# TensorE's order in a fused graph-network kernel: two transposes and the distance products move between convolution taps

**Trace summary.** One profiled execution on the slowest core, in us unless ns is written; L12 is line 12 of the kernel. 1 busy time (PEld: TensorE's weight loads), 2 busy tenths in 40 slices (PEclk: granted clock), 3 DMA queues, 4 the chain that ended last, 5 costly groups with the idle time before them and its releaser, 6 DMA issues.

```text
span 857.5 us, 15736 instructions
## 1 busy us (share of the span) xinstructions
PE 802.0 (94%) x4673; PEld 637.3 (74%) x4673; DVE 654.0 (76%) x1885; ACT 480.5 (56%) x935; POOL 418.9 (49%) x451
## 2 busy tenths in 40 slices
PE   9899999999999999999999998868899999999995
PEld 7678778778788788788787687757877777676663
DVE  5768768768768768768668667599689999668896
ACT  1344454454444444443454454289799999278883
POOL 0454444444345335336335345100777777159996
PEclk9999999999999999999999999955999999999998
DMA  7021121121120220220220200084024324144432
GB/s 248 24 73 54 47 98 50 48 98 37 61 98 26 72 98 19 79 98 12 86 98 9 89 24 15 26 285 157 25 75 110 98 86 147 62 124 135 127 96 62
DMA packets 50865, 70.18 MB, mean 82 GB/s; under 512 B 3793, under 2 KB 22033, under 8 KB 50705
## 3 DMA queue, kind: packets, MB, share of 16 engines
q1 hardware_dynamic: 50400, 69.65, 24.9%
q10 hardware_dynamic: 432, 0.15, 0.1%
HBM read 52.98 MB, written 16.81 MB: 81 GB/s over the span
## 4 chain that ended last, share of the span: by engine, by line
PE 63%; DVE 15%; ACT 9%; issue 8%; POOL 3%; DMA 1%; DVEq 0%; SPq 0%; POOLq 0%; ACTq 0%
PE bank L1517 17%; PE bank L1521 9%; PE bank L1522 8%; PE bank L1523 8%; PE wide L1517 7%; PE bank L1744 3%; ACT zT L899 2%; ACT AT L899 2%; DVE nT L1224 2%; PE bank L1527 2%; PE bank L1757 2%; PE wide L1757 1%; ACT nT L862 1%; DVE ghT L1219 1%; DVE nT L1211 1%
## 5 line engine op out<-in xcount | busy, mean ns | idle before, releaser
L1521 PE MATMUL bank<-c_hi,conv_hi 128*128 128x256 f32 x416 | 124.0, 298 | 0.0
L1522 PE MATMUL bank<-c_lo,conv_hi 128*128 128x256 f32 x416 | 118.0, 284 | 0.0
L1523 PE MATMUL bank<-c_hi,conv_lo 128*128 128x256 f32 x416 | 117.7, 283 | 0.0
L679 POOL TENSOR_TENSOR AT_lo<-AT,AT_hi 128x512 fp32r<-128x512 f32 x64 | 82.0, 1304 | 72.5 <-ACT AT_hi L803 72.5
L1521 PEld LDWEIGHTS bank<-c_hi,conv_hi 128*128 128x128 f32 x416 | 79.1, 190 | 9.4 <-issue 5.9
L1522 PEld LDWEIGHTS bank<-c_lo,conv_hi 128*128 128x128 f32 x416 | 79.0, 190 | 0.7
L1523 PEld LDWEIGHTS bank<-c_hi,conv_lo 128*128 128x128 f32 x416 | 79.2, 190 | 0.0
L727 POOL TENSOR_SCALAR zT<-AT,c,d 128x512 f32<-128x512 f32 x64 | 56.4, 885 | 29.9 <-PE bank L1744 19.6
L718 POOL TENSOR_TENSOR AT<-AT,hidT 128x512 f32<-128x512 f32 x32 | 40.7, 1273 | 48.7 <-ACT hidT L891 48.7
L662 POOL TENSOR_TENSOR x_lo<-x1T,x_hi 128x512 fp32r<-128x512 f32 x16 | 22.0, 1378 | 84.5 <-ACT x1T L799 84.5
L1517 PE MATMUL bank<-adj,xk 128*128 (+1 forms) x128 | 58.6, 598 | 0.1
(11 more groups left out here) (314 smaller groups left out, 2347.0 us busy)
## 6 DMA issues: line engine op xcount, KB each, us to landing
adj<-adj_t SPq DMA_DIRECT2D x23, 1024.0 KB, 7.2
xk<-x_tok SPq DMA_DIRECT2D x16, 256.0 KB, 2.9
xT<-x_fm SPq DMA_DIRECT2D x16, 256.0 KB, 3.0
x_dram<-c1w SPq DMA_DIRECT2D x16, 256.0 KB, 2.0
wh_dram<-whk SPq DMA_DIRECT2D x16, 256.0 KB, 2.1
ebc<-ei_dram SPq DMA_DIRECT2D x16, 256.0 KB, 3.3
whk<-wh_dram SPq DMA_DIRECT2D x16, 256.0 KB, 2.6
hp_dram<-nT SPq DMA_DIRECT2D x16, 256.0 KB, 2.1
```

Source lines behind the costliest of these rows:

```text
L679: pool.tensor_tensor(ATp[1][:, c, :], AT[:, c, :], ATp[0][:, c, :].bitcast(F32), ALU.subtract).then_inc(s_al, 1)
L1521: pe.matmul(out_, w[0], x[0], start=start, stop=False)
L1522: pe.matmul(out_, w[0], x[1], start=False, stop=False)
L1523: return pe.matmul(out_, w[1], x[0], start=False, stop=stop)
```

**Old kernel.**

- time, median of 3 runs: 859.87 us (859.06 to 861.19)
- the profiled execution's own time: 859.27 us
- its span: 857.5 us
- TensorE (PE) busy: 802.0 us, 94%
- VectorE (DVE) busy: 654.0 us, 76%
- ScalarE (ACT) busy: 480.5 us, 56%
- GpSimd (POOL) busy: 418.9 us, 49%
- chain that ended last: PE 63%, DVE 15%, ACT 9%, issue 8%, POOL 3%

**Task.**

```python
# layer 0
h = (1.0 + eps) * x + einsum('bnm,bmd->bnd', adj, x)
x = layernorm(x + relu(h @ W1 + b1) @ W2 + b2)
# layer 1
h = relu(bn(conv1d(xc, conv1_w, 0)))              # xc: x with features first
x_conv = relu(bn(conv1d(h, conv2_w, 8)) + xc).T   # 17 taps
s = x @ w_se.T + b_se                             # 3 columns
A = exp(-(sq_i + sq_j - 2 s_i . s_j)) * mask      # mask is adj
x_nmp = A @ relu(x @ w_msg.T + b_msg)
gi = concat([x_conv, x_nmp]) @ w_ih.T + b_ih
gh = x @ w_hh.T + b_hh
r, z = sigmoid(gi_r + gh_r), sigmoid(gi_z + gh_z)
out = (1 - z) * tanh(gi_n + r * gh_n) + z * x
x = layernorm(x + out)
# layer 2: Wh = x @ W.T, scores Wh @ a1 and Wh @ a2, attention with batch norms; layer 3: attention
```

**Patch.** Three calls of TensorE's stream change place in each iteration; nothing is added or left out, and no other engine's program changes. `turn_v(t - 1)` moves from ahead of the convolution to behind the first two taps of part 0. The four transposes of F_ move from behind three taps to behind seven. The four distance products move from the end of part 0 to behind the first three taps of part 1. The wait for `s_cvx` stays ahead of the first tap.

```diff
                     aggregate(t + 1)
                 if not first:
-                    turn_v(t - 1)
-                if not first:
                     pe.wait_ge(s_cvx, 2 * t)
...
-                conv(0, 0, 3)
+                conv(0, 0, 2)
+                if not first:
+                    turn_v(t - 1)
+                conv(0, 2, 7)
                 pe.wait_ge(s_F, S_STEPS * (t + 1))
                 for c in range(C):
                     ins = pe.transpose(bank[6][:, c * P:(c + 1) * P], F_[:, c * 48:c * 48 + P].bitcast(F32), ident[:])
                 ins.then_inc(s_Ft, 1)
-                conv(0, 3, TAPS)
+                conv(0, 7, TAPS)
+                conv(1, 0, 3)
                 if not first:
                     pe.wait_ge(s_gh, t)
                 pe.wait_ge(s_Lt, t + 1)
...
                     mm(bank[DIST[c]][:], Lt[:, c * P:(c + 1) * P], Rt[:], True, True).then_inc(s_dist, 1)
-                conv(1, 0, TAPS).then_inc(s_cv, 1)
+                conv(1, 3, TAPS).then_inc(s_cv, 1)
```

**Estimate beforehand.** TensorE was taken as the bound in the recurrence over sixteen batches, idling only in two short waits per batch; gaining 0.4 to 0.5 us per batch over 14 to 15 batches, 6.5 us, gave 853.5 us, range 850.0 to 857.2.

**Effect.** Run time stayed within half a per cent, up by 0.45%.

The changed kernel takes 863.56 us (median of 5 runs, 862.65 to 864.31) beside 859.4 us for the kernel before (5 runs now, the three of the table above among them): a ratio of 1.0045, 95% interval 1.0031 to 1.006. It is slower by 0.45%, clear of the noise, where faster was forecast.

What follows compares the result with a forecast made beforehand.

Steps and rivals of the forecast that it cites:

- The F_ wait goes: Ahead of the factors' four transposes on TensorE: the wait for VectorE's F_ chain, 0.85 us a batch, disappears.
- The first tap cannot come earlier: Start of each batch's convolution: c_lo already releases the first tap, so the output's turn, hidden before, now costs 0.4 to 0.5 us.
- The gross gain of 0.5 us a batch: TensorE's sum per batch: 0.85 us for the F_ wait, plus about 0.15 for the drain, minus 0.4 to 0.5 for the turn.
- Part may be given back: Behind the factors' transposes: VectorE's work starts some 0.9 us later, and ScalarE's hidT may start some 0.2 us late.
- The path named for the other side, at 863 us: Later VectorE and ScalarE chain delays hidden layer, rows product and x1's turn by over 0.5 us a batch; slower, chance 0.05.
- The middle batches alone were summed: The forecast took a gain of 0.4 to 0.5 us per batch over 14 to 15 batches, 6.5 us in all.
- cost nothing themselves: Distance products three taps into the next phase: no cost, since they only follow Lt and Rt, with about 0.9 us to spare.

**Why the prediction was wrong.**

**The main cause.** The change delays TensorE's transposes of F_, and so VectorE's whole queue behind them, by 0.8 us a batch. VectorE's fourth AT product of a batch (exp of the distances times adj) then starts about 0.1 us behind a subtraction of GpSimd on 512 columns (AT_lo) and takes 1.755 us instead of 0.68. yk, layer 0's normed output, comes late, and its turn on TensorE (`turn_x1`) waits 0.8 us in each middle batch. That is more than the 0.6 us that a batch had gained, so a batch takes 32.72 us for 32.57, and the kernel 863.6 us for 859.4 (1.7 us of it in the last batch, below). With the transposes two taps earlier the product was not held, and the kernel took 853.7 us. With GpSimd's subtractions cut to 64 columns the changed order took 852.7 us and the old order, so cut, 860.1 us.

**The F_ wait goes: right.** 11.9 us of it before, none in the changed kernel.

**The first tap cannot come earlier, since c_lo releases it: right.** It starts 10.73 us after the turn of yk, for 10.74. The output's turn used to stand in that shadow. The prediction priced its move at 0.4 to 0.5 us; putting the turn back ahead of the first tap gave 0.45 us a batch (856.1 us for 863.6).

**The gross gain of 0.5 us a batch: right, a little low.** At the hidden layer TensorE was 0.68 us ahead of the kernel before, and with short subtractions on GpSimd a whole batch was 0.64 us shorter (32.57 to 31.93).

**"Part may be given back", 0.0 to 0.1 us in the sum: the step that failed.** The prediction saw that Rt, the statistics, h_lo and the AT products come 0.9 us later, and priced only ScalarE's hidT. It took every VectorE operation at its old length. In its new place one of them got 1.07 us longer because of the GpSimd operation beside it, and with it 0.8 us a batch was given back (31.93 us with GpSimd's subtractions cut short, 32.72 without the cut). The trace of the kernel before had the sign, though not in the rows that the prediction used. There h_lo, with two operands of 128x512, starts behind GpSimd's xk and takes 1.67 us, where AT products of the same size take 0.68:

```profile
330.45 1.67 DVE L1045 TENSOR_TENSOR h_lo<-c1w,h_hi 128x512 fp32r<-128x512 f32 x1
```

```profile
330.05 1.51 POOL L657 TENSOR_TENSOR xk<-xk,row 128x512 f32<-128x512 f32 x1
```

**The path named for the other side, at 863 us: half right, and the number in part by luck.** The prediction said that the later chain would delay the hidden layer, the rows product and x1's turn. Only x1's turn was late. The hidden layer came 0.68 us earlier and the rows product 0.64. It also took the whole loss to lie in the middle batches, which lost 2.1 us; the rest lies in the last batch. Its chance of 0.05 for a slower kernel was too low.

**The middle batches alone were summed: a term left out.** The last batch has no aggregation of a next one, so TensorE idles 3.7 us ahead of its first work on the convolution (4.4 us in the changed kernel). It then works at a granted clock of 0.50 (518.6 to 522.0 us; 0.54 from 523.4 to 527.1 in the changed kernel) where the middle batches have 1.00, and a tap takes 0.64 us for 0.35. The three slow taps cover the wait for F_, so there is none to win. TensorE's turn of yk and distances there, before and then changed:

```profile
508.51 0.66 PE L1527 MATMUL bank<-ident,yk 128*128 128x128 f32 x4
...
524.41 0.50 PE L1517 MATMUL bank<-Rt,Lt 16*128 16x512 f32 x1
```

```profile
511.81 0.66 PE L1527 MATMUL bank<-ident,yk 128*128 128x128 f32 x4 [0.80 <-DVE yk L101]
...
529.49 0.50 PE L1517 MATMUL bank<-Rt,Lt 16*128 16x512 f32 x1
```

From the one to the other it is 15.90 us before and 17.68 in the changed kernel (+1.8), and from the same turn to the product on esum, near the batch's end, 34.16 and 35.89 (+1.7). In all the kernels measured the two moved together to 0.1 us, with one exception of 0.3. Of the 1.8 us, the distances' place is 0.7 (16.95 us with them put back) and the turn's 0.4 (17.24 us with it put back); the rest was not isolated. So the sum is 14 times 0.15 = 2.1 us in the middle batches and 1.7 us in the last: 3.9 us, for 4.2 measured. For the order with earlier transposes, 14 times -0.57 plus 2.3 is -5.7 us, for -5.6 measured, and for the other variants the same sum comes within 0.5 us of the measured difference.

**The distances "cost nothing themselves": half right.** They never waited for Lt or Rt in the changed kernel. But they cost 0.7 us in the last batch, and their place sets when TensorE reaches the hidden layer, and with it GpSimd's AT_lo. With the distances back at the end of part 0 and the transposes left late, they waited 0.3 us a batch for Rt, AT_lo started behind the fourth product, the product took 0.7 us, and the kernel took 859.55 us. So the late transposes and the distances behind three more taps make the collision only together: each taken back alone frees the product.

**What to carry to other kernels.**

When a reorder makes another engine's queue late, lay that queue in its new place beside GpSimd's operations before calling the delay slack: in this kernel VectorE operations with two operands in SBUF that fell behind a long GpSimd one were held by it (AT 1.755 us for 0.68), and the profile shows that as a longer busy time, not as a wait. Look in the trace before the change for an operation that takes longer than others of its size. An operation that moves out of a wait that stays is paid in full (0.45 us for the turn). Sum the first and last iterations of a loop apart from the middle ones, since other things bound them.

**What the runs showed of the hardware.**

A VectorE operation that started beside a running GpSimd one showed as one long operation that ends behind it. AT took 1.755 us for 0.68 when it started 0.1 us behind a GpSimd subtraction of 1.31 us, and ended 0.55 us after it. h_lo took 1.67 us and ended 0.56 us after GpSimd's xk; a subtraction of its size takes 0.69. An operation on only 128x4 elements was held as well, 0.98 us for 0.17, until 0.03 us after the end of GpSimd's. So each ended behind GpSimd's operation by its usual time less some 0.13 us.

The operation that started first was the one that ran. With VectorE 0.35 us or about 0.2 us ahead, the AT product took its usual 0.68 us, and it was GpSimd's three AT_lo that took longer, 3.96 and 4.08 us for 3.75. Operations with one of their operands in PSUM were not held: trT (0.74 us) and the first yk (0.67 us) ran beside an AT_lo at their usual length.

The Trainium skill, "SBUF — State Buffer", section "Who interferes with whom", says that a VectorE instruction with two SBUF inputs contends with a GpSimd instruction that reads SBUF, and that the order of issue, not the shape of the operation, decides which of the two blocks. The AT product (two SBUF inputs, 1.755 us for 0.68) and the order of starts agree. The same section lists `tensor_scalar` among the operations that can enter a mode with two ports and then contend; na_v is one, and its 0.98 us agrees, though no run here tells its port mode.

What stays open: in the profiled execution of the changed kernel the first aggregation took 5.11 us, waiting for a transfer of adj, where most others took 3.59 us. The kernel with short subtractions in the changed order had 5.03 us, the other changed orders had 3.59, so it is not put down to the order; no run isolated it. It bears on that one execution: there the changed kernel is 1.15 us late already at the first turn of yk (53.71 us for 52.56), which the sum over batches above leaves out.
